# A four-stage chain of layers on one core: the first and the last stages cut into pieces of 256 tokens, with a new order of work

## The diff under test

Stage 0 and what follows it up to the experts' input are now done in three pieces, samples 0-1, 2-3 and 4-7. The first two experts run on samples 0-1, then on samples 2-3, in chunks of 256 tokens; the last two experts of the second half run on samples 4-5 and then on 6-7, so there are 18 slots and 80 chunks. The style network comes before and among the first piece's work instead of after the first half's norms, and its weights are loaded ahead of the rest of the small weights. The Newton root on VectorE becomes a power on GpSimd; the scaling that VectorE shared for the first half is ScalarE's alone. The last norm and the turn are done for samples 0-3, 4-5 and 6-7. Three of the last four slots and the last one of the first half are added by VectorE. The residual for 6-7 is added to the output bank behind the last gate. `early` is the distance of `output` behind `hidden`.

```diff
-SLOTS = ((0, 0), (0, 1), (0, 2), (0, 3), (0, 4), (1, 0), (1, 1), (0, 5),
-         (1, 2), (0, 6), (1, 3), (0, 7), (1, 4), (1, 5), (1, 6), (1, 7))
+FRONT = ((0, 2), (2, 4), (4, 8))
+SLOTS = ((0, 4, 0), (0, 4, 1), (0, 4, 2), (0, 4, 3), (0, 4, 4), (4, 8, 0), (4, 8, 1), (0, 4, 5), (4, 8, 2), (0, 4, 6),
+         (4, 8, 3), (0, 4, 7), (4, 8, 4), (4, 8, 5), (4, 6, 6), (4, 6, 7), (6, 8, 6), (6, 8, 7))
...
-LAG = 4
-DIRECT = (AT[0, NE - 1], AT[1, NE - 2], AT[1, NE - 1])
+
+
+def chunks():
+
+    for lo, hi in FRONT[:2]:
+        for s in range(2):
+            for c in range(FC):
+                yield s, c, lo, hi, lo + s, c * (hi - lo) * T, (lo - SLOTS[s][0]) * T
+    for s in range(2, NS):
+        lo, hi, e = SLOTS[s]
+        for c in range(FC):
+            if hi - lo == G:
+                yield s, c, lo, hi, 2 * s + c // 2, c % 2 * GT, 0
+            else:
+                yield s, c, lo, hi, 14 + s, c * (hi - lo) * T, 0
+
+
...
+def early(n):
+
+    return 7 if n < 24 else 4
...
-            sp.dma_start(xf[:, half[0]], x_feat[:, half[0]]).then_inc(ld_xf[0], 16)
-            sp.dma_start(intb[:], ints.partition_broadcast(P)).then_inc(ld_int, 16)
-            sp.dma_start(xf[:, half[1]], x_feat[:, half[1]]).then_inc(ld_xf[1], 16)
-            sp.dma_start(wsm[:], w_small).then_inc(ld_small, 16)
-            sp.dma_start(cst[:], consts).then_inc(ld_small, 16)
+            sp.dma_start(wl0[:, 0:4, :], w_l0[:, 0:4, :]).then_inc(ld_wl0a, 16)
+            for f in range(2):
+                cols_f = cols_of_tokens(*FRONT[f])
+                sp.dma_start(xf[:, cols_f], x_feat[:, cols_f]).then_inc(ld_xf[f], 16)
+            at = W_COLS["down"][0]
+            sp.dma_start(wsm[:, 0:at], w_small[:, 0:at]).then_inc(ld_style, 16)
+            sp.dma_start(cst[:], consts).then_inc(ld_cst, 16)
+            sp.dma_start(xf[:, half[1]], x_feat[:, half[1]]).then_inc(ld_xf[2], 16)
             sp.dma_start(rowp[:], rows.partition_broadcast(P)).then_inc(ld_rows, 16)
             sp.dma_start(w1raw[:, 0:2, :], w1[:, 0:2, :]).then_inc(ld_first[0], 16)
             sp.dma_start(w2raw[:, 0:2, :], w2[:, 0:2, :]).then_inc(ld_first[1], 16)
+            sp.dma_start(wsm[:, at:], w_small[:, at:]).then_inc(ld_small, 16)
...
-            inverse_root(n1, 0)
-            inverse_root(n2, 0)
-            inverse_root(n1, 1)
-            inverse_root(n2, 1)
+            inverse_root(n1, 0, 2)
+            inverse_root(n2, 0, 2)
+            inverse_root(n1, 2, 4)
+            inverse_root(n3, 0, 2)
+            inverse_root(n2, 2, 4)
+            inverse_root(n3, 2, 4)
+            inverse_root(n1, 4, 8)
+            inverse_root(n2, 4, 8)
             add_out(0)
-            inverse_root(n3, 1)
+            inverse_root(n3, 4, 8)
             for s in range(1, 4):
                 add_out(s)
             pick_adapters()
-            for s in range(4, 13):
-                if s not in DIRECT:
+            for s in range(4, LAST_SUMMED):
+                if s != LAST_OF_FIRST:
                     add_out(s)
-            inverse_root(n4, 0)
-            add_out(13)
-            inverse_root(n4, 1)
+            inverse_root(n4, 0, 4)
+            add_out(LAST_SUMMED)
+            inverse_root(n4, 4, 6)
+            inverse_root(n4, 6, 8)
...
-            gelus(0)
+            for f, n in L0_ORDER[0:10]:
+                gelu(f, n)
+            bring_in(ACT.Exp)
             first_high(0)
-            gelus(1)
             first_high(1)
-            bring_in(ACT.Exp)
             act.wait_ge(style_pre, 1)
             A_(gexp[:], gabs[:], ACT.Exp, scale=-1.0).then_inc(style_exp, 1)
             act.wait_ge(style_exp, 1)
             A_(gln[:], gexp[:], ACT.Ln, bias=1.0).then_inc(style_ln, 1)
-            bring_in(ACT.Exp)
-            first_sum(0)
-            styled(0, range(2, G), hs_part)
-            first_high(2)
+            bring_in(ACT.Gelu)
+            gelu(2, 0)
+            gelu(2, 1)
+            styled(0)
+            gelu(2, 2)
+            gelu(2, 3)
+            act.wait_ge(ld_small, 16)
             for u in range(NU):
-                relu(2 * u)
-                if u == 0:
+                relus(u)
+                if u == 1:
+                    gelu(2, 4)
+                    first_sum(0)
+                    bring_in(ACT.Exp)
+                    first_high(2)
+                    styled(1)
+                    first_high(3)
                     gate_exp(0)
...
-            adapter_gelu(1)
+                    adapter_gelu(0, 4, 1)
+            adapter_gelu(4, 6, 2)
+            adapter_gelu(6, 8, 3)
...
+            def normed(f, root):
+
+                dve.wait_ge(inv_ready, root)
+                for b in range(*FRONT[f]):
+                    ins = V.tensor_scalar(z[:, b, :], x1[:, b, :], n2.mv[:, b, 0:1], n2.inv[:, b:b + 1],
+                                          ALU.subtract, ALU.mult)
+                ins.then_inc(z_ready, 1)
...
+            def turned_stats(f):
+
+                dve.wait_ge(zT_mm, f + 1)
+                stats(turned_part, n3, *FRONT[f])
+                root = variance(n3, *FRONT[f], TOK_EPS, lng2[:])
+                for i in range(2):
+                    link(shift(i, f))
+                return root
...
+            def add_gated(s):
+
+                lo, hi, e = SLOTS[s]
+                g, cols = within_half(lo, hi)
                 dve.wait_ge(out_gated, s + 1)
-                dve.wait_ge(out_added[g], 16 * e)
-                V.tensor_tensor(x2T[g], x2T[g], gated[s % NRING], ALU.add).then_inc(out_sum, 1)
...
+                dve.wait_ge(out_added[g], 16 * (LAST_ADDED[g] + 1))
+                if lo == G and e == NE - 1:
+                    dve.wait_ge(out_sum, 2)
+                V.tensor_tensor(x2T[g][:, cols], x2T[g][:, cols], gated[s % NRING][:, 0:(hi - lo) * T],
+                                ALU.add).then_inc(out_sum, 1)
...
+            subjects()
             branch_masks()
-            biased(0)
-            masked(0)
-            subjects()
-            biased(1)
-            masked(1)
+            branch_biases()
+            biased(0, 2)
+            masked(0, 2)
             style_step(1, seT[:], SE, None, False)
-            dve.wait_ge(ld_small, 32)
-            V.tensor_tensor(adapt_w[0:A, :, A], adapt_w[0:A, :, A], ws("emb", A), ALU.add).then_inc(adapt_in, 1)
+            biased(2, 4)
+            style_step(2, hyp1[:], SH, col(C_HB1), True)
+            masked(2, 4)
+            style_step(3, hyp2[:], SH, col(C_HB2), False)
+            q0 = first_stats(0)
+            style_step(4, sty1[:], SH // 2, col(C_SB1, SH // 2), True)
             dve.wait_ge(ld_rows, 16)
...
             style_rows()
+            normed(0, q0)
+            q1 = first_stats(1)
+            q0 = turned_stats(0)
+            style_sums()
+            style_factors(0, q0)
             first_low(0)
...
             split_styled(0)
             first_low(1)
+            first_rows(1)
+            second_rows(1, q1)
+            q1 = second_stats(1)
+            biased(4, 8)
+            normed(1, q1)
+            masked(4, 6)
+            q1 = turned_stats(1)
+            masked(6, 8)
+            style_factors(1, q1)
+            dve.wait_ge(ld_small, 16)
+            V.tensor_tensor(adapt_w[0:A, :, A], adapt_w[0:A, :, A], ws("emb", A), ALU.add).then_inc(adapt_in, 1)
+            first_low(2)
+            split_styled(1)
             best_logits(0)
             combine(0)
-            root = first_stats(1)
-            first_rows(1, root)
-            root = second_stats(1, root)
-            dve.wait_ge(inv_ready, root)
+            q2 = first_stats(2)
+            first_rows(2)
+            first_low(3)
+            second_rows(2, q2)
+            q2 = second_stats(2)
+            first_low(4)
+            dve.wait_ge(inv_ready, q2)
             V.scalar_tensor_tensor(nmr[:, gs[1]], n2.mv[:, gs[1], 0], -1.0, n2.inv[:, gs[1]],
                                    ALU.mult, ALU.mult).then_inc(nmr_ready, 1)
...
             gate_out(0)
-            turned_stats(1)
-            root = variance(n3, 1, TOK_EPS, lng2[:])
-            for i in range(3):
-                link(shift(i, 1))
-            dve.wait_ge(inv_ready, root)
-            style_factors(1)
-            first_low(4)
             gate_out(1)
-            dve.wait_ge(hs_ready[1], 1)
-            split_styled(1)
+            q2 = turned_stats(2)
+            style_factors(2, q2)
+            gate_out(2)
...
+            root = last_stats(0, 4, 1)
+            gate_out(NS - 5)
+            turned_rows(0, 4)
+            last_rows(0, 4, root)
+            gate_out(NS - 4)
+            add_gated(NS - 4)
             gate_out(NS - 3)
-            last_rows(0, root)
+            add_gated(NS - 3)
             gate_out(NS - 2)
-            add_direct(NS - 2)
+            add_gated(NS - 2)
+            q2 = last_stats(4, 6, 2)
             gate_out(NS - 1)
-            root = last_stats(1)
-            last_rows(1, root)
+            turned_rows(4, 6)
```

(153 more changed lines are left out.)

420 lines of the change are left out of this document (193 added, 227 removed).

## What the kernel has to compute

```python
# stage 0: per sample one of three small networks, then a layer norm over features
out_nr  = gelu(x @ w1_nr + b1_nr) @ w2_nr + b2_nr
out_tsr = gelu(x @ w1_tsr + b1_tsr) @ w2_tsr + b2_tsr
h       = gelu(gelu(x @ w1_sr + b1_sr) @ w2_sr + b2_sr)        # 128 -> 256 -> 128
out_sr  = h @ w3_sr + b3_sr
y = x + choose(condition, out_nr, out_tsr, out_sr)
x = layernorm(y) * gamma + beta
# stage 1: norm over features, norm over tokens, style from a small network, 8 experts, top 2
h = layernorm(x) * ln_g + ln_b
h_norm = (h - h.mean(tokens)) * rsqrt(h.var(tokens) + 1e-08)
hyp = relu(subj_emb[subject] @ hyp_w1 + b) @ hyp_w2 + b
gamma, beta = split(relu(hyp @ sty_w1 + b) @ sty_w2 + b)
h = h_norm * (softplus(gamma) + 1e-08) + beta
gates, idx = top_k(softmax(h @ router_w), 2); gates /= gates.sum()
hid = relu(h @ exp_w1[e] + exp_b1[e])                          # 128 -> 512, every expert
x = x + sum_e combine[e] * (hid @ exp_w2[e] + exp_b2[e])       # 512 -> 128
# stage 2: an adapter chosen per sample, residual, layer norm
hidden = gelu(x @ down_W.T + down_b)                           # 128 -> 32
hidden = hidden @ expert_W[domain].T + expert_b[domain] + domain_emb[domain]
x = layernorm(hidden @ up_W.T + up_b + x) * ln_gamma + ln_beta
# stage 3: features in fours, turned by the sample's angles theta and phi
```

## Baseline

| what | value |
|---|---|
| time, median of 3 | 150.6 us |
| the profiled execution's own time | 150.72 us |
| its span | 148.8 us |
| PE busy | 136.8 us (92%) |
| DVE busy | 90.7 us (61%) |
| ACT busy | 91.8 us (62%) |
| POOL busy | 22.3 us (15%) |
| granted TensorE clock, mean | 0.978 |
| DMA | 16.30 MB, mean 109 GB/s |

### Its profile

The page is one execution under the profiler, slowest core; times in us unless marked ns, Lnnn a source line. Parts: engine busy times, 40 slices in busy tenths (PEclk is TensorE's granted clock), DMA queues, the critical chain, the costliest instruction groups (busy, mean ns, idle before and its releaser), DMA issues.

```text
span 148.8 us, 1975 instructions
## 1 busy us (share of the span) xinstructions
PE 136.8 (92%) x596; PEld 95.8 (64%) x596; DVE 90.7 (61%) x312; ACT 91.8 (62%) x154; POOL 22.3 (15%) x35
## 2 busy tenths in 40 slices
PE   7899989999889999999999979999999999999800
PEld 7458449986456666566677858888888687654500
DVE  0197878899625636982358947675657354952193
ACT  3072566868436695667798979999989373330100
POOL 4000220002202222043201011020220011400020
PEclk9999999999999999999999999999999999999965
DMA  4799920000027541244704299742642104050002
GB/s 104 258 399 439 433 95 4 0 0 0 0 97 239 100 70 21 49 73 141 215 1 75 56 271 268 181 94 50 129 114 45 70 0 70 2 141 4 0 0 70
DMA packets 6619, 16.30 MB, mean 109 GB/s; under 512 B 904, under 2 KB 1344, under 8 KB 6224
## 3 DMA queue, kind: packets, MB, share of 16 engines
q1 hardware_dynamic: 4384, 12.15, 23.9%
q0 software_dynamic: 1936, 3.43, 13.1%
q10 hardware_dynamic: 288, 0.59, 1.1%
HBM read 12.18 MB, written 0.57 MB: 86 GB/s over the span
## 4 chain that ended last, share of the span: by engine, by line
PE 72%; DVE 15%; issue 4%; DMA 3%; POOL 2%; ACT 2%; DVEq 0%; POOLq 0%
PE bank L1171 16%; PE bank L1149 9%; PE bank L1153 8%; PE bank L1150 8%; PE bank L1166 5%; PE bank L1168 5%; PE bank L1167 4%; PE bank L1051 3%; DVE n_st L704 3%; DMA wl<-w_l 3%; PE bank L1182 2%; POOL n_inv L431 2%; PE bank L1175 2%; PE bank L1189 1%; DVE branch L912 1%
## 5 line engine op out<-in xcount | busy, mean ns | idle before, releaser
L545 ACT ACTIVATE w2m<-bank,wsm 128x512 f32<-128x512 f32 x48 | 32.8, 684 | 20.7 <-PE bank L1153 19.4
L1149 PE MATMUL bank<-hsh,w1h 128*128 128x512 f32 x64 | 35.0, 546 | 1.3 <-DVE w1l L689 1.3
L1153 PE MATMUL bank<-hsl,w1h 128*128 128x512 f32 x64 | 25.3, 395 | 0.0
L1150 PE MATMUL bank<-hsh,w1l 128*128 128x512 f32 x64 | 25.2, 394 | 0.0
L1171 PE MATMUL bank<-w2m,w2raw 128*128 128x512 f32 x48 | 24.2, 592 | 0.0
L878 DVE TENSOR_TENSOR hidl<-w2m,hidh 128x1024 fp32r<-128x1024 f32 x12 | 14.7, 1224 | 14.5 <-ACT hidh L549 14.5
L549 ACT ACTIVATE hidh<-bank,wsm 128x512 fp32r<-128x512 f32 x32 | 21.8, 681 | 0.0
L1149 PEld LDWEIGHTS bank<-hsh,w1h 128*128 128x128 f32 x64 | 12.1, 188 | 9.2 <-issue 7.3
L1150 PEld LDWEIGHTS bank<-hsh,w1l 128*128 128x128 f32 x64 | 12.1, 189 | 6.7 <-issue 5.3
L431 POOL TENSOR_TENSOR n_inv<-n_v,expo 128x4 f32<-128x4 f32 x7 | 7.2, 1023 | 50.5 <-DVE n_v L713 50.5
L545 ACT ACTIVATE hid_more<-bank,wsm 128x512 f32<-128x512 f32 x16 | 10.8, 685 | 6.2 <-PE bank L1153 6.1
(11 more groups left out here) (173 smaller groups left out, 207.4 us busy)
## 6 DMA issues: line engine op xcount, KB each, us to landing
xb<-gates_all SPq DMA_DIRECT2D x8, 256.0 KB, 3.6
cg<-gates_all SPq DMA_DIRECT2D x8, 256.0 KB, 3.9
branch<-z POOLq DMA_DIRECT2D x7, 256.0 KB, 4.4
w1raw<-w SPq DMA_DIRECT2D x1, 1536.0 KB, 11.8
w2raw<-w SPq DMA_DIRECT2D x1, 1536.0 KB, 15.1
branch<-x POOLq DMA_DIRECT2D x6, 256.0 KB, 3.4
rot<-rot_all SPq DMA_DIRECT2D x1, 1536.0 KB, 7.8
wsm<-w_small SPq DMA_DIRECT2D x1, 730.0 KB, 7.3
```

The costliest lines, as they stand in the source:

```text
L545: ins = A_(chunk(hid, n), src, ACT.Relu, bias=b)
L1149: M(o, w1h[w][:, cs], flat(hsh, g), start=True, stop=False)
L1150: M(o, w1l[w][:, cs], flat(hsh, g), start=False, stop=False)
L1153: M(o, w1h[w][:, cs], flat(hsl, g), start=False, stop=True).then_inc(hid_mm, 1)
```

## On the chip

Change in run time: -1.3%.

The changed kernel takes 149.47 us, the median of 4 runs (147.66 to 149.99), against 150.63 us for the kernel before on the same chip (150.56 to 150.67). The ratio is 0.9874, with a 95% interval of 0.9841 to 0.9908. The ratio leaves the run at 149.99 us out as a slow one and the median doesn't, so the ratio says 1.9 us and the medians 1.2 us. The forecast was 143.5 us, and its range of 140.0 to 147.5 us doesn't hold the time. The four runs of the kernel before spread over 0.11 us here and those of the changed one over 2.3 us; that turns out to matter. (Beside the experiments the kernel before took 150.43 to 151.47 us in 20 more runs, and 153.05 us in one.)

The account below looks back on a forecast made before the run. It took TensorE to have no slack in the middle, with a norm chain ahead and a tail behind: 150.6 - 5.9 (front) - 3.7 (tail) + 2.5 (small matmuls, stalls) = 143.5 us, range 140.0 to 147.5 us.

Parts of the forecast that it names:

- four outputs further: Front: by about 39 us TensorE has done its work of 41.52 us before, plus four outputs of 0.86 us, 3.4 us.
- 5.9 us of gain: Front, up to the third expert: 2.5 + 3.4 us gained by halved tokens and an earlier style network.
- The step that failed: Front: first expert matmul near 22.5 us, then two experts on 256 tokens, next features and second half's stage 0 by 39 us.
- The first statistics: Front, ahead of the experts: expected near 11 us instead of 15.53 us, with half the tokens.
- The end came as forecast: Tail behind the last expert output: half of the 7.4 us from down product to the two products goes, 3.7 us.
- small matmuls and stalls in both parts: Costs against the gains: 32 chunks of 256 tokens, about 1 us, and stalls near the end, about 1.5 us.
- The forecast's way to the other side: Front gains nothing through delayed weights and gates, and the crowded end stalls TensorE: about 151.5 us; slower had chance 0.07.

## Review

### Why the prediction was wrong: the front moved TensorE's work instead of removing its lost time

**The main cause: what stood ahead of the experts now stands behind them.** The forecast had the experts start at 22.5 us and TensorE by 39 us as far as 41.52 us before and four outputs further: 5.9 us of gain. The new front together with the old end measured 151.03 us, 0.9996 [0.9958, 1.0035] of the kernel before. In the changed kernel the experts did start 4.5 us earlier (26.09 against 30.59 us), but the down product of the first half (the adapter's first matmul), which stands behind the same TensorE work in both, came at 116.44 us instead of 116.05 us. The timeline of TensorE in the changed kernel, between the first and the third expert, shows what took the time:

```profile
29.32 0.60 PE L1183 MATMUL bank<-cst,x 128*128 128x128 f32 x4
...
31.48 0.38 PE L1177 MATMUL bank<-cst,z 128*128 128x128 f32 x2
...
33.43 0.38 PE L1133 MATMUL bank<-cst,xb 128*128 128x128 f32 x2
...
36.11 1.06 PE L1144 MATMUL bank<-w2m,branch 128*128 128x128 f32 x8
37.00 0.96 PE L1190 MATMUL bank<-wsm,hs 128*128 128x8 f32 x8
37.81 0.36 PE L1223 MATMUL bank<-hsh,w1h 128*128 128x256 f32 x1
```

From 33.43 to 37.81 us TensorE does the second half's branch products (3.6 us) and the routing of the first half (0.8 us). Before, the first half's routing and all the branch products were done by 30.59 us. These 4.4 us make up nearly all of the 4.5 us of the earlier start. TensorE is busy for all 19.00 us from 26 to 45 us, so the front is not waiting there, it is working.

**The step that failed has two parts.** The forecast did count the second half's stage 0 as work still to be done, but left 16.5 us for all that TensorE does between the first and the third expert (22.5 to 39 us). It takes 18.6 us: 26.09 to 44.71 us in the changed kernel, and 18.5 to 18.6 us in each of the six others with the new front, with TensorE busy throughout. That is 2.1 us. The other part is the start, 26.09 instead of 22.5 us, 3.6 us. Together they are the 5.7 us between the 5.9 us of the forecast and the 0.2 us by which TensorE was ahead at the third expert. Where the start did come as forecast, at 22.22 us, with the softplus and the filler ahead of the experts left out, the down product came 3.6 us earlier than before, not 5.9 us.

**There was too little lost time to win 5.9 us.** Between the first load and the third expert this is what TensorE lost in the kernel before, in its timeline. Filler is matmuls whose result nobody reads:

```profile
4.85 4.12 PE L1051 MATMUL bank<-xf,wl 128*128 128x512 f32 x8 [0.40 <-DMA wl<-w_l]
...
21.16 0.28 PE L1090 MATMUL bank<-hyp,wsm 128*64 128x8 f32 x2 [0.61 <-DVE hyp L674]
...
26.65 3.29 PE L1102 MATMUL bank<-cst 128*128 128x128 f32 x28
...
41.52 0.47 PE L1149 MATMUL bank<-hsh,w1h 128*128 128x512 f32 x1 [1.26 <-DVE w1l L689]
```

That is 3.3 us of filler, and waits of 1.3 and 0.6 us. With half a microsecond at the first pass (0.95 us from its start to the next one's, where the others take 0.43 us) it is some 5.7 us, so a gain of 5.9 us asked for all of it. The changed kernel has lost time of its own in their place: 1.8 us in its first eight passes (3.75 us, where 1.97 us is possible), 2.2 us of filler and waiting from 22.50 to 24.70 us, 0.4 us by a later first load (5.29 against 4.85 us), and waits of 0.4 us for the style network and 0.3 us at 61.1 us. Its experts' matmuls up to the down product, with 16 chunks of 256 tokens in place of 8 of 512, take TensorE 0.8 us more (79.8 against 79.0 us, each from its start to the next one's). That is 5.9 us in all, about as much as before.

**The first piece was expected at the experts at 22.5 us and came at 26.09 us.** The first statistics stood at 14.39 us, not at 11 us; from there it took 11.7 us, where 11.5 us were forecast. So what is missing against the forecast is missing ahead of the first statistics. One part is TensorE's clock, which rose late: with 9 instead of 7 filler products ahead of the first load TensorE had its full clock when the tokens arrived (the early clock, from here on). The eight passes took 1.97 us, the first statistics stood at 13.10 us, the experts began at 24.80 us, and the median fell from 149.47 to 148.00 us. In the changed kernel's trace TensorE ran at the lower of its two levels, 1.2 GHz, until about 9 us (passes of 256 columns started every 0.43 us until then and every 0.22 us after); before, it ran at 2.4 GHz from about 5.8 us. The column of the granted clock says 1.00 for both stretches, and only the lengths of the passes tell. The kernel before shows no such groups of run times (24 of its 25 runs took 150.43 to 151.47 us). Its first gelu waits for the bias columns until 7.08 us anyway, which may hide a late clock; no trace of it shows one.

The other part is 2.1 us at the early clock, 13.10 against 11 us. In the chain that ended last of that run it is the load of the samples' integers, which ends at 7.07 us, then VectorE's masks from them, ready at 10.36 us, then TensorE's branch products from 10.79 us. In the changed kernel's own trace the masks were ready at 10.1 us, but the branch products began at 12.08 us, behind three matmuls of the second piece and two of the style network; with the clock up early that delay is 0.4 us. No run took this part by itself.

**ScalarE and the filler held the first piece too.** Three table loads of 1.28 us each stand between the first and the second half's gelus. Without the softplus and these loads, and without the eight filler products ahead of the experts, the kernel took 146.90 us (0.9750 [0.9704, 0.9797]). In its profiled execution, with the early clock, the experts start at 22.22 us, which is about the 22.5 us of the forecast, and the down product comes 2.7 us earlier than in the changed kernel with 9 instead of 7 filler products at the start. Of these, some 0.5 us are the table loads', 1.3 us the filler's, and 0.8 us came from neither, but from a load that ended 0.8 us sooner in that execution. The Trainium skill's "ScalarE: Activation LUTs", section "What ACT_TABLE_LOAD costs", has 1283 ns for a load; the trace agrees with 1.28 us.

**The end came as forecast.** 3.7 us were expected to go behind the last output, and 3.5 us went (11.9 to 8.4 us). 2.5 us were put down for small matmuls and stalls in both parts. The last output came 2.5 us later, 0.4 us of it from ahead of the down product of the first half; of the rest, the adapter's down product, the token rows and the up product for samples 4-5 are 1.8 us (0.62 + 0.45 + 0.71), where the kernel before had only 0.9 us of such products ahead of its last output, and two waits stand in the chain that ended last of the changed kernel, the first for a summing DMA, the second for the gelu behind the relus:

```profile
128.70 3.35 DMA branch<-x
...
132.49 0.49 DVE x L951
...
133.00 0.44 DVE branch L962
...
133.48 0.62 PE bank L1253 x2
...
136.28 0.46 ACT wl L577
...
136.78 0.71 PE bank L1268 x4
```

By its timeline TensorE waits 0.3 us ahead of the down product at 133.48 us and 0.5 us ahead of the up product at 136.78 us. With the gelu for samples 4-5 put ahead of the last relu the kernel took 149.01 us, which its interval does not part from the changed kernel's. The end in pieces was worth 1.7 us (149.72 against 148.00 us, with the new front and 9 fillers in both) and 1.6 us in the medians with 7 fillers (151.03 against 149.47 us).

**The sum as measured.** In medians the new front is worth 1.0 us with 9 fillers (150.76 to 149.72 us), the end 1.7 us, and with 7 fillers the late clock takes back 1.5 us: 1.2 us in all, up to rounding and the spread of the kernel before. The forecast had 5.9 us, 3.7 us and -2.5 us. The direction was right, and the size four to six times too large. The forecast's way to the other side had VectorE and ScalarE's table loads delay the weights of experts 2 to 4 so far that the front gains nothing. With 7 fillers the front did gain nothing in the median, but not in that way: TensorE was busy throughout from 26 to 45 us, and the table loads held the first piece, for 0.5 us.

What stays open: why the changed kernel seems to draw the late clock in most of its runs while the kernel before doesn't suffer. TensorE stood still for 0.84 us ahead of its first load (0.40 us before), but that alone does not decide. With 7 fillers the first passes were slow in the profiled executions with 0.84 us (the changed kernel) and 0.54 us (without the softplus), and fast in those with 0.48 us (without the softplus and the filler ahead of the experts), 0.89 us (the new front with the old end) and 1.30 us (the earlier gelu at the end).

### What to carry to other kernels

Price a reordered front by TensorE's lost time (idle, filler, passes at half speed) ahead of a marker that stands behind the same work in both kernels, not by how early the main loop begins: work that moves behind the start comes back in full. If you price it by the start, add up the matmuls from there to the marker one by one; here that stretch was put at 16.5 us and took 18.6 us. Where a short first chain stands at the start, keep TensorE busy with filler until the first operands land (all 9 runs with it were fast here, 5 of 14 without), and look for the rise of the clock in pass lengths. A fixed number of filler products on the path turns into a wait itself once the operands come earlier.

### What the runs showed of the hardware that was not expected

The rise of TensorE's clock differs from run to run. The record of the clock in the traces starts, at the full 2.4 GHz, at 9.39 us in the changed kernel and at 9.76 us in that without the softplus, the two with slow first passes, and at 4.14 to 5.72 us in the six other profiled kernels. A late rise costs 1.3 us at the first expert and at the first half's down product, and the two groups of run times of the new front with the old end lie 1.7 us apart in their medians. With 7 filler products ahead of the first load it took 149.36 to 149.81 us in 4 runs and 150.90 to 151.84 us in 6; with 9 fillers all 5 runs took 149.47 to 149.83 us, and the changed kernel's 4 took 147.74 to 148.19 us instead of 147.66 to 149.99 us. The Trainium skill's "TensorE: Matmul & The Clock Gate", section "What's actually happening", says that the hardware's watch is free-running and does not reset when a kernel starts, so that the moment of the rise varies, by 500 ns either way. The traces agree that it varies, but over 5.6 us (4.14 to 9.76 us). That all 9 runs with filler up to the first load fell in the faster group, where 5 of 14 with 7 fillers did, is a finding of these runs; each run's clock was only seen where it was profiled, and that the run times fall in groups by the clock is argued from there.

The granted clock in the rows of the profiles is 1.00 from 0 us on, also where a pass of 256 columns took 3.75 / 8 = 0.47 us instead of 1.97 / 8 = 0.25 us (both counting the last pass's drain).
